# Scan phase of a token tower: convolution taps folded into the projection matmuls, and a third decay buffer

**Trace summary.** One profiled execution on the slowest core, in us unless ns is written; L12 is line 12 of the kernel. 1 busy time (PEld: TensorE's weight loads), 2 busy tenths in 40 slices (PEclk: granted clock), 3 DMA queues, 4 the chain that ended last, 5 costly groups with the idle time before them and its releaser, 6 DMA issues. The chain is left out here.

```text
span 3512.1 us, 45024 instructions
## 1 busy us (share of the span) xinstructions
PE 2845.4 (81%) x12060; PEld 1612.5 (46%) x12061; DVE 2009.4 (57%) x3188; ACT 1398.5 (40%) x2445; POOL 1997.7 (57%) x1133
## 2 busy tenths in 40 slices
PE   4679999847877887787878787878766669999998
PEld 3557777611222221222212221222125669999998
DVE  2212332249789878888898888888847721111111
ACT  1212222235555555455545454455423323333332
POOL 5401111137788877887779777877857733333333
PEclk8869999958888888888888888888875589999999
DMA  4300000023213321223213221222213367776675
GB/s 118 94 14 14 13 13 13 10 78 111 94 49 102 102 92 62 98 90 102 84 66 102 93 99 48 98 95 81 76 50 109 103 159 162 162 162 163 163 164 117
DMA packets 182580, 318.20 MB, mean 91 GB/s; under 512 B 29828, under 2 KB 84765, under 8 KB 182278
## 3 DMA queue, kind: packets, MB, share of 16 engines
q1 hardware_dynamic: 153734, 285.28, 26.8%
q0 software_dynamic: 28800, 32.40, 5.0%
HBM read 245.60 MB, written 59.48 MB: 87 GB/s over the span
## 5 line engine op out<-in xcount | busy, mean ns | idle before, releaser
L778 POOL TENSOR_TENSOR arena<-arena 128x1024 f32<-128x1024 f32 x336 | 787.0, 2355 | 150.5 <-PE ps L1260 150.5
L1879 DVE TENSOR_TENSOR_SCAN ps<-ps,arena 128x1024 f32<-128x1024 f32 x288 | 658.5, 2286 | 222.7 <-ACT ps L1464 210.7
L1260 PE MATMUL ps<-arena,fold 128*32 128x512 f32 x1536 | 465.3, 693 | 343.6 <-DVE arena L1870 194.2
L1464 ACT ACTIVATE ps<-arena,nega 128x510 f32<-128x510 f32 x768 | 492.0, 673 | 24.6 <-DVE arena L1879 17.3
L708 POOL DMA_INDIRECT out_dram<-arena x136 | 212.0, 1559 | 466.2 <-DMA out_dram<-arena 233.0
L1205 PE MATMUL ps<-arena,wconv 128*96 128x512 f32 (+1 forms) x704 | 413.7, 706 | 2.1 <-DVE arena L1820 2.1
L959 PE MATMUL ps<-arena 96*128 96x128 f32 x3264 | 388.2, 276 | 0.0
L959 PEld LDWEIGHTS ps<-arena 96*128 96x128 f32 x3264 | 384.0, 193 | 0.0
L1260 PEld LDWEIGHTS ps<-arena,fold 128*32 128x32 f32 x1536 | 61.8, 115 | 676.2 <-issue 403.8
L1885 DVE TENSOR_TENSOR arena<-ps,arena 128x1024 f32<-128x1024 f32 x288 | 352.6, 1224 | 11.0
L1405 ACT ACTIVATE arena<-ps 128x768 f32<-128x768 f32 x136 | 110.2, 810 | 453.9 <-PE ps L959 453.9
(11 more groups left out here) (250 smaller groups left out, 4436.7 us busy)
## 6 DMA issues: line engine op xcount, KB each, us to landing
arena<-w_dram SPq DMA_DIRECT2D x136, 576.0 KB, 4.6
arena<-dt_scratch SPq DMA_DIRECT2D x192, 256.0 KB, 3.0
arena<-u_scratch SPq DMA_DIRECT2D x192, 256.0 KB, 3.5
arena<-bc_scratch SPq DMA_DIRECT2D x120, 256.0 KB, 3.7
arena<-slots_scratch SPq DMA_DIRECT2D x136, 97.0 KB, 3.3
dt_scratch<-arena SPq DMA_DIRECT2D x48, 256.0 KB, 3.6
u_scratch<-arena SPq DMA_DIRECT2D x48, 256.0 KB, 4.1
out_dram<-H SPq DMA_DIRECT2D x16, 384.0 KB, 2.6
```

Of the source, the lines that this page charges most:

```text
L778: nc.gpsimd.tensor_tensor(hb[k % HRING], ub[q % 2], Bb[j][m].unsqueeze(1).broadcast_to([P, 2, BT]), ALU.mult)\
L1260: last = nc.tensor.matmul(ps[r:r + 32, 4, :], fold[:, :], hb[k % HRING][:, s, :], start=(m == 0), stop=(m == GROUPS - 1))
L1464: last = nc.scalar.activation(ps[:, b + s, :].rearrange("p (s t) -> p s t", s=SPB)[:, :, 1:SEQ], dtb[q % 2][:, s, :].rearrange("p (s t) -> ...
L1879: V.tensor_tensor_scan(out=buf if k in ON_POOL else da, data0=da, data1=buf, initial=0.0, op0=ALU.mult, op1=ALU.add).then_inc(scan.sem, 1)
```

**Timings so far.**

| what | value |
|---|---|
| time, median of 3 runs (range) | 3512.76 us (3508.86 to 3517.07) |
| profiled execution: its own time, its span | 3513.94 us, 3512.1 us |
| granted TensorE clock, mean of the span | 0.861 |
| busy share of the span: PE, DVE, ACT, POOL | 81%, 57%, 40%, 57% |
| scan phase | slices 11 to 30 of 40 below, some 1,750 us |

**Reference program.**

```python
def _mamba(x, m_in_w, m_conv_w, m_conv_b, m_xproj_w, m_dt_w, m_dt_b, m_A_log, m_D, m_out_w):
    xm, z = jnp.split(x @ m_in_w, 2, axis=-1)
    xc = lax.conv_general_dilated(jnp.swapaxes(xm, 1, 2), m_conv_w[:, None, :], window_strides=(1,),
                                  padding=[(D_CONV - 1, 0)], feature_group_count=D_INNER, ...)   # 4 taps, per channel
    xm = silu(jnp.swapaxes(xc + m_conv_b[None, :, None], 1, 2))
    dt, Bm, Cm = jnp.split(xm @ m_xproj_w, [DT_RANK, DT_RANK + D_STATE], axis=-1)
    dt = softplus(dt @ m_dt_w + m_dt_b)
    dA, dBx = exp(dt[..., None] * -exp(m_A_log)), dt[..., None] * Bm[:, :, None, :] * xm[..., None]
    hs = scan(lambda h, a, b: a * h + b, dA, dBx)          # along the sequence
    y = jnp.einsum('lbdn,bln->bld', hs, Cm) + m_D * xm
    return (y * silu(z)) @ m_out_w

x_gcn = xn @ gcn_w + conv7(xn)
gate = sigmoid(x_gcn @ gate_gcn_w + x_mamba @ gate_mamba_w + biases)
out = layernorm((gate * x_gcn + (1 - gate) * x_mamba) @ out_w + out_b + x)
```

**Modification.**

- The four taps are multiplied into the x half of the projection weights once, ahead of the phase. The projection of a channel tile becomes six accumulated matmuls (`conv_in`) in place of two, and the twelve VectorE operations of `conv_dve` go. ScalarE's silu reads the sums from PSUM, with the bias, a channel tile at a time.
- z of tiles 0 and 1 is projected at steps 20 and 21 of the block before, of tile 2 at step 1; through banks 5 and 6. The gate's matmuls use bank 7, and ScalarE copies them out before the tanh.
- Steps 5, 8, 13 and 16 keep their decays in a third buffer (`spare`) in SBUF; the other 20 alternate between the two in PSUM. Those four steps are also the ones whose product GpSimd forms (six before).
- ScalarE writes the decays of a step ahead of its other work of that step, and loads its exp/ln table by hand. `y_dve` moves up to just behind scans 8, 16 and 0. The places of the other pieces among the steps move by a few steps.

```diff
-ON_POOL = (3, 7, 11, 15, 19, 23)
-GCN_AT = {11: 2, 14: 2, 15: 2, 16: 1, 17: 2, 18: 2, 19: 2, 20: 2, 21: 2, 22: 1, 23: 1}
+ON_POOL = (5, 8, 13, 16)
+SPARE = (5, 8, 13, 16)
+GCN_AT = {13: 1, 14: 2, 15: 3, 16: 3, 17: 1, 18: 1, 20: 1, 21: 1, 22: 3, 23: 3}
...
+def decay_home(k):
+    return 4 if k in SPARE else 2 * (sum(n not in SPARE for n in range(k)) % 2)
...
+        def conv_in(pe, i, j, f):
...
+            for n in range(CTAPS):
+                nc.tensor.matmul(ps[:, 5 + f, :], wcx[:, n, f * P:(f + 1) * P], xnT[j][0:P, 0, :, n:n + SEQ],
+                                 start=(n == 0), stop=False)
+            for n in range(0, CTAPS, 2):
+                last = nc.tensor.matmul(ps[:, 5 + f, :], wcx[:, CTAPS + n // 2, f * P:(f + 1) * P],
+                                        xnT[j][0:P, 1, :, n:n + SEQ], start=False, stop=(n == CTAPS - 2))
...
         def body_pe(pe, i, j, front=True, back=True):
...
+                if k == 1:
+                    z_proj(pe, i, j, 2)
...
-                        in_proj(pe, i + 1, 1 - j, 0)
-                        in_proj(pe, i + 1, 1 - j, 1)
+                    if k == 6:
+                        conv_in(pe, i + 1, 1 - j, 0)
                     if k == 8:
-                        in_proj(pe, i + 1, 1 - j, 2)
+                        conv_in(pe, i + 1, 1 - j, 1)
+                    if k == 9:
+                        conv_in(pe, i + 1, 1 - j, 2)
...
+        def decay_buf(k):
+            b = decay_home(k)
+            return spare if k in SPARE else ps[:, b:b + 2, :]
...
         def xm_silu_act(act, i, j):
-            act.wait_ge(conv_ch.sem, conv_ch.at(i))
-            nc.scalar.activation(xm[j], xm[j], ACT.Silu).then_inc(xm_silu.sem, 1)
+            act.wait_ge(mo_ready.sem, mo_ready.at(i - 2))
+            for f in range(DT3):
+                act.wait_ge(in_ready.sem, in_ready.at(i, f + 1))
+                nc.scalar.activation(xm[j][:, f, :], ps[:, 5 + f, :], ACT.Silu, bias=cb[:, f:f + 1])\
+                    .then_inc(xm_silu.sem, 1)
...
                 if k == 11:
+                    z_silu_act(act, i)
+                    if back:
+                        tanh_act(act, i - 1)
                     if front:
                         xm_silu_act(act, i + 1, 1 - j)
-                    if back:
-                        tanh_act(act, i - 1)
-                    z_silu_act(act, i)
-                    if back:
-                        half_act(act, i - 1)
+                    exp_ln_table(act)
...
         def scan_dve(dve, i, j, k):
-            da, buf = flat(ps[:, b:b + 2, :]), flat(hb[k % HRING])
+            da, buf = flat(decay_buf(k)), flat(hb[k % HRING])
             V.tensor_tensor_scan(out=buf if k in ON_POOL else da, data0=da, data1=buf, initial=0.0,
                                  op0=ALU.mult, op1=ALU.add).then_inc(scan.sem, 1)
...
         def body_dve(dve, i, j, front=True, back=True):
             for k in range(STEPS):
                 scan_dve(dve, i, j, k)
+                if k in (8, 16):
+                    y_dve(dve, i, j, k // 8 - 1)
+                if back and k == 0:
+                    y_dve(dve, i - 1, 1 - j, 2)
...
+                if k not in ON_POOL:
+                    product_dve(dve, i, j, k)
...
-                    if k in (8, 9, 10):
-                        conv_dve(dve, i + 1, 1 - j, k - 8)
```

More of the change, by code:

```diff
@@ L80, in pool_steps, with decay_before @@
     return sum(n in ON_POOL for n in range(k + 1))
+def decay_home(k):
+    return 4 if k in SPARE else 2 * (sum(n not in SPARE for n in range(k)) % 2)
+def decay_before(k):
+    n = (k - 1) % STEPS
+    while decay_home(n) != decay_home(k):
+        n = (n - 1) % STEPS
+    return n
+assert (STEPS - len(SPARE)) % 2 == 0 and set(SPARE) <= set(ON_POOL)
 def nth(steps, name):
@@ L115, in build @@
         H = sb("H", [P, NT, D])
-        ARENA = 32600
+        ARENA = 31200
         arena = sb("arena", [P, ARENA])
@@ L298, in build @@
         flat = lambda v: v.rearrange("p a b -> p (a b)")
-        n2w, n2b = (carve(P, D) for _ in range(2))
+        n2w, n2b = wo[:, :], lnbrow[:, :]
         zero4 = carve(P, 4)
         half = carve(P, 1)
-        sp1 = carve(P, DT3, BT)
-        up_ = carve(P, DT3, BT)
+        front_rows = carve(P, 2 * DT3, BT)
+        sp1 = front_rows[:, 0:DT3, :]
+        gate = front_rows[0:KP, 2:4, :]
+        spare = front_rows[:, 4:6, :]
+        u_row = lambda f: front_rows[:, (4, 5, 3)[f], :]
+        cwb = front_rows.rearrange("p a b -> p (a b)")[:, 0:CTAPS * DI].rearrange("p (a b) -> p a b", a=CTAPS)
         zs = carve(P, DT3, BT)
@@ L544, in store @@
             sp.sem_inc(s_alone, 1)
-            for src, dst, ready in ((sp1, dts, None), (up_, us, u_kept)):
+            for src, dst, ready in ((sp1[:, f, :], dts, None), (u_row(f), us, u_kept)):
                 if ready is not None:
@@ L598, in _ @@
                     shift(sp, 2 * q + j, q, j)
-            sp.dma_start(win[0], d["win"][0:P, :]).then_inc(s_wc, 16)
-            sp.dma_start(win[1], d["win"][P:D, :]).then_inc(s_wc, 16)
+            sp.dma_start(wz[0], d["win"][0:P, DI:2 * DI]).then_inc(s_wc, 16)
+            sp.dma_start(wz[1], d["win"][P:D, DI:2 * DI]).then_inc(s_wc, 16)
+            for n in range(CTAPS):
+                sp.dma_start(wcx[:, n, :], d["win"][0:P, 0:DI]).then_inc(s_wc, 16)
+            for n in range(CTAPS // 2):
+                sp.dma_start(wcx[0:LOW, CTAPS + n, :], d["win"][P:D, 0:DI]).then_inc(s_wc, 16)
+                sp.dma_start(wcx[LOW:P, CTAPS + n, :], d["win"][P:D, 0:DI]).then_inc(s_wc, 16)
+            for f in range(DT3):
+                sp.dma_start(cws[:, f * P:(f + 1) * P].rearrange("n p -> p n"), d["vc_ch"][:, f * CTAPS:(f + 1) * CTAPS],
+                             allow_slow_non_contiguous=True).then_inc(s_wc, 16)
             sp.dma_start(vc[:, 38:42], d["norm1"]).then_inc(s_wc, 16)
@@ L627, in _ @@
             sp.sem_inc(s_alone, 1)
+            sp.wait_ge(s_wc, 16 * 44)
+            sp.sem_inc(s_alone, 1)
+            sp.dma_start(cwb.rearrange("p a b -> p (a b)"), cws.rearrange("n c -> (n c)").partition_broadcast(P))\
+                .then_inc(s_wc2, 16)
             sp.dma_start(wgcn, d["wgcn"]).then_inc(s_wc2, 16)
@@ L814, in u_gp @@
                 gp.wait_ge(stored[f].sem, stored[f].at(i - 1))
+                gp.wait_ge(scan.sem, scan.at(i - 1, SPARE[-1] + 1))
             else:
                 gp.wait_ge(sp_log.sem, sp_log.at(i))
-                nc.gpsimd.tensor_tensor(sp1[:, 2, :], sp1[:, 2, :], up_[:, 2, :], ALU.add).then_inc(dt2_kept.sem, 1)
+                nc.gpsimd.tensor_tensor(sp1[:, 2, :], sp1[:, 2, :], u_row(2), ALU.add).then_inc(dt2_kept.sem, 1)
                 gp.wait_ge(dt2_kept.sem, dt2_kept.at(i))
@@ L833, in body_gp @@
                     hc_gp_step(gp, i, j, k)
+                if back and k == 1:
+                    yz_gp(gp, i - 1, 1 - j, 1)
                 if front and k == 1:
                     rs_c_step(gp, i + 1, 1 - j)
-                if back and k == 1:
-                    yz_gp(gp, i - 1, 1 - j, 1)
                 if back and k == 6:
                     diff_gp(gp, i - 1)
-                if back and k == 12:
+                if back and k == 14:
                     fuse_gp(gp, i - 1)
@@ L845, in body_gp @@
                     yz_gp(gp, i, j, 0)
-                if back and k == 18:
+                if back and k == 19:
                     root_o(gp, i - 1)
-                if back and k >= 21:
-                    tail_gp(gp, i - 1, k - 21)
+                if back and k == 22:
+                    tail_gp(gp, i - 1, 0)
+                if back and k == 23:
+                    tail_gp(gp, i - 1, 1)
+                    tail_gp(gp, i - 1, 2)
         @block.gpsimd
@@ L1088, in att_pe @@
             for t in range(TPB):
-                last = nc.tensor.matmul(tile_in(0, t), oTs[:, t * P:(t + 1) * P], wo[:, :], start=True, stop=True)
+                last = nc.tensor.matmul(tile_in(0, t), oTs[:, t * P:(t + 1) * P], wo[0:KV, :], start=True, stop=True)
             last.then_inc(att_ready.sem, 1)
@@ L1157, in transposes_c @@
             last.then_inc(xnT_ready.sem, 1)
[L1159 to L1167, removed]
+        def conv_in(pe, i, j, f):
+            if f == 0:
                 pe.wait_ge(xnT_kept.sem, xnT_kept.at(i))
             elif f == 2:
-                pe.wait_ge(z_kept.sem, z_kept.at(i - 1))
-            bank, c = (7, DI + f * P) if z else (5 + f, f * P)
-            nc.tensor.matmul(ps[:, bank, :], win[0][:, c:c + P], xnT[j][0:P, 0, :, TAPS // 2:TAPS // 2 + SEQ],
+                pe.wait_ge(gt_kept.sem, gt_kept.at(i - 2))
+            for n in range(CTAPS):
+                nc.tensor.matmul(ps[:, 5 + f, :], wcx[:, n, f * P:(f + 1) * P], xnT[j][0:P, 0, :, n:n + SEQ],
[3 more added lines that the diff above has]
+                                        xnT[j][0:P, 1, :, n:n + SEQ], start=False, stop=(n == CTAPS - 2))
+            last.then_inc(in_ready.sem, 1)
```

(162 more changed lines are left out.)

127 lines of the change are left out of this document (48 added, 79 removed).

**Outcome.** The edit cost 1.9% of the run time.

The changed kernel takes 3579.64 us (median of 4 runs, 3578.29 to 3583.64) against 3512.10 us before (median of 4; the three runs in the table of before gave 3512.76): a ratio of 1.0188, 95% interval 1.0164 to 1.0212. It is slower by 67 us, where 139 us less were forecast.

The account below looks back on a forecast made before the run. The prediction took VectorE to bound the scan phase, narrowly. Its terms, -14.7 + 4 + 2 = -8.7 us a block over 16 blocks, gave -139 us: 3374 us, range 3280 to 3470.

Parts of the forecast that it names:

- 9.1 us of convolution leave VectorE, 2.4 us of products come: VectorE's work in a block: three heads and nine taps go, 9.1 us; two more products come, 2.4 us.
- 8 of the 13 us of decay waits are saved: Scans wait 13 us a block for ScalarE's decays; writing these first, with a third buffer, saves 8.
- The scans on SBUF cost 1 us each, 4 us a block: Four scans a block read two SBUF operands and exclude GpSimd: about 1 us each, full price 3.9.
- TensorE's 24 more passes set a floor near 104 us a block, and about 2 us are lost in its waits: Added passes at 0.60 us, 14.5 us a block, lift TensorE from 90 to 104; some 2 us of gain lost.
- The sum, -8.7 us a block: Net change of a block: -14.7 saved, +4 for scans on SBUF, +2 lost in TensorE's waits.
- The slower case: Four scans each pay 3.9 us, decay waits stay: +8.9 us a block, 3655 us; chance of slower 0.10.

**Why the prediction was wrong.**

The main cause of the slowdown, shown: in the middle of each block VectorE stops for state sums that TensorE has not formed yet, 23.8 us a block, against 0.15 before. Two things make the sums late, and taking back either one gives more than the 67 us lost.

- The added conv matmuls run ahead of the sums. With four of the six matmuls of each channel tile left out the kernel took 3465.4 us in place of 3579.6 (ratio 0.9865 to the kernel before, 0.9848 to 0.9881).
- The sums of steps 13 to 15 stand behind dt matmuls whose input waits for GpSimd's `fuse` of the block before, since the gate and the softplus share SBUF rows. With the gate alone given its own space the kernel took 3492.6 us, a little faster than before the change (ratio 0.9941, 0.9925 to 0.9958).

With both edits it took 3422.3 us (ratio 0.9762), and about half of the stop was left, 12.1 us a block.

Point by point:

- *9.1 us of convolution leave VectorE, 2.4 us of products come: right.* VectorE's work went from 98.2 to 90.5 us a block. That includes 1.2 us of contention and shorter small operations (one on 128x4 elements fell from 4,093 to 1,551 ns).
- *8 of the 13 us of decay waits are saved: right in direction, too cautious.* They fell from 13.2 to 1.4 us a block, 11.8 saved. Table loads fell from 52 to 26 in 1,500 us, decays are written ahead of the other work of a step, a third buffer holds some, and ScalarE gets ahead while VectorE stops for the sums; the runs do not part these.
- *The scans on SBUF cost 1 us each, 4 us a block: too high on VectorE, and nothing was put down for GpSimd.* They took 2,573 ns against 2,286 in PSUM, so 1.15 us a block for four. With the four matmuls left out they took 3,049, with `y` moved back 3,145, so the price shifts with the schedule. GpSimd paid more: its dt·B·x products rose from a mean of 2,356 to 2,498 ns (one form of them to 2,710), and the second half of `fuse` from 2,349 to 4,200, under the scan of step 16; all of it together is an estimated 6 us a block (262, 39 and 13 operations in 1,500 us). The 1.85 us of `fuse` lie on the way to the late state sums. The Trainium skill, page "SBUF — State Buffer", section "Who interferes with whom", says that a VectorE instruction with two SBUF inputs contends with a GpSimd instruction that reads SBUF. The trace agrees: 4,200 against 2,349 ns.
- *TensorE's 24 more passes set a floor near 104 us a block, and about 2 us are lost in its waits: this is the step that failed.* It weighed TensorE by its sum of work in a block. That sum rose from 90.8 to 98.7 us (an added pass took 0.46 us, where 0.60 was used), TensorE still stood idle for 20 us of 119, and the floor was never reached. What counted was when it works: in one block it was busy for 25.77 us of the 26 around the conv matmuls, while VectorE waited for sums behind them. The wait that the gate's new rows add was put at nothing. Before, TensorE waited 11.8 us a block for VectorE's `y`; with `y` moved up VectorE waits for TensorE at that place. The 2 us were 23.7.
- *The sum, -8.7 us a block:* by the rows it is -7.7 (work) -11.8 (decays) +23.7 (state sums) +0.9 (output at step 17), +5.1 in place of -8.7. By the count of scans in 1,500 us the block grew from 114.3 to 119.2 us. The whole phase grew by 57.6 us, 3.6 a block, and 7.7 us more lie behind its last scan, which no row here explains.
- *The slower case was forecast through the wrong cause:* full contention of four scans, with the decay waits as they were. Neither it nor the sum has a term for state sums that hold up VectorE.

Does TensorE simply lack time? Over a whole block it does not: it was idle for 20 us of 119. In the steps with the conv matmuls it hardly had any left (25.77 of 26 us busy). Leaving out four of the six gave back 114 us, two thirds of what the added passes cost, and left a stop of 12.2 us at step 16. Moving the seven-tap matmuls behind the sums of steps 13 to 15, with the gate in its own space and TensorE's work unchanged, took another 0.65 points off the ratio. VectorE's wait for the output matmuls of step 17 then rose from 18.6 to 62.9 us in 1,500, as it would where TensorE is short of time. So it is shown that the added passes make the sums late, but not how much of that is their place in the queue and how much their time.

That `y` was put too early is not the cause by itself: moved back alone it gave 14 us, because the dt operations of step 16 then waited 11.6 us for the same softplus; moved back with the gate in its own space it gave 0.42 points. What stays open is the rest: with the gate's space and the old amount of matmul work VectorE still stops 165 us in 1,500 for state sums. The change also moved `fuse` two steps later, and no run undoes that.

**What to carry to other kernels.**

An engine's idle time is no room for work that is put ahead of what another engine waits for: read, for each result that crosses engines, what stands before it in its producer's queue. Before a buffer is shared to save space, follow the wait that it adds to its end; here two shared rows tied the front of one block to the back of another and cost 87 us. When a wait vanishes after an operation is moved, look for it at the next operation that needs the same result.

**What the runs showed of the hardware.**

TensorE's clock fell in a pause. In the changed kernel it was granted 1.00 from 1610 to 1636, with 25.77 of 26 us busy. From 1644 to 1660 it was granted 0.50, just behind 3.04 us in which TensorE waited for ScalarE's copy of the low-rank projection (full is 2.4 GHz, the lower level is 1.2):

```profile
1610.00:1636.00 26.00, 25.77 (x72) 8.81 (x68) 19.75 (x13) 11.97 (x20) 20.96 (x9) 1.00 0.16 60
1644.00:1660.00 16.00, 10.53 (x13) 2.63 (x14) 5.83 (x3) 7.49 (x13) 11.01 (x5) 0.50 0.57 182
```

The dt passes there took 1,109 ns on average against 763 before, just ahead of the sums that VectorE waited for. With the gate in its own space, where the 5.37 us wait for the softplus is gone and the 3.04 us remain, they still took 1,035:

```profile
L1240 PE MATMUL ps<-PT,wz_wdt 13*128 13x512 f32 x78 | 68.0, 1035 | 39.9 <-ACT PT L1582 39.5 <-ACT arena L1593 0.3
```

An added conv pass, in a row with others of its kind, took 144.5 / 312 = 0.46 us of TensorE's time; the forecast had used 0.60.
